# The attention mask of the deep stream: written into the score banks by ScalarE, where TensorE multiplied it in

### What is the reference?

```python
def local_attention(q, k, v):
    b, h, n, d = q.shape
    w = WINDOW                      # 32
    ...                             # bq: windows of q; bk2, bv2: the window before and the own one
    mask = (it < jb) | (it > jb + w) | (jb == -1)
    sim = jnp.einsum('bhwie,bhwje->bhwij', bq, bk2) * QK_SCALE
    sim = jnp.where(mask, -jnp.finfo(sim.dtype).max, sim)
    attn = jax.nn.softmax(sim, -1)
    out = jnp.einsum('bhwij,bhwje->bhwie', attn, bv2)
    return out.reshape(b, h, n, d)
```

### What was edited?

A new slot, `mk`, stands behind `ot` 0. In it ScalarE copies the mask (bfloat16, broadcast over heads and both banks) into the 128 x 1024 of `pair`. TensorE's first score matmul waits for the semaphore of that copy, `masked`, where it waited for `lot`, and accumulates onto what ScalarE wrote; the two identity matmuls are gone. So that matmuls with `start=False` accumulate, two matmuls with zeros open the banks once ahead of the stream, and the `pv` matmuls set `start` only at `c == 0`.

```diff
-            ("ot", -3, 0), ("shift", 1, 0), ("fres", -9, 0), ("sim", -2, 0), ("ad", 0, 2),
+            ("ot", -3, 0), ("mk", -2, 0), ("shift", 1, 0), ("fres", -9, 0), ("sim", -2, 0), ("ad", 0, 2),
...
             elif kind == "sim":
                 if k == 0:
                     pe.wait_ge(s["ring_ev"], SLACK + ring_no(L, ("tr", J, 3)) + 1)
-                    pe.wait_ge(s["lot"], SLACK + T)
-                    if J == 0:
-                        pe.wait_ge(s["blk"], SLACK + DEEP)
-                    for par in range(2):
-                        pe.matmul(ps[4 + par][:, :], identb[:, :],
-                                  maskb[:, 0 if t else 1, :, :].rearrange("p h j -> p (h j)"),
-                                  start=True, stop=False)
+                    pe.wait_ge(s["masked"], SLACK + T + 1)
+                    carry_wait(pe)
...
                             mm = pe.matmul(ps[4 + par][32 * w:32 * w + 32, 64 * c:64 * c + 64], q, keys,
-                                           start=False, stop=(c == 7))
+                                           start=False, stop=(c == 7), skip_group_check=True)
...
                                            ptl[lo:lo + 64, c, 32 * w:32 * w + 32],
-                                           vals[lo:lo + 64, g // 2, 64 * c:64 * c + 64], start=True, stop=True)
+                                           vals[lo:lo + 64, g // 2, 64 * c:64 * c + 64], start=(c == 0),
+                                           stop=(c == 7), skip_group_check=True)
...
+            elif kind == "mk":
+                act.wait_ge(s["lot"], SLACK + T)
+                if J == 0:
+                    act.wait_ge(s["opened"], SLACK + 1)
+                act.activation(pair[:, :].rearrange("p (a h j) -> p a h j", a=2, h=8),
+                               maskb[:, 0 if t else 1, :, :].unsqueeze(1).to_broadcast([128, 2, 8, 64]), ACT.Copy)\
+                   .then_inc(s["masked"], 1)
...
             deep_pe(pe, Y)
+            pe.wait_ge(s["blk"], SLACK + DEEP)
+            for par in range(2):
+                mm = pe.matmul(ps[4 + par][:, :], zerob[:, 0:128], zerob[:, :], start=True, stop=True)
+            mm.then_inc(s["opened"], 1)
             stream(pe, stream_pe)
```

More of the change, by code:

```diff
@@ L1483 @@
 mixed rk rk_mm ksq rv v_mm mu xs lblk uw qk_mm rope ring_ev ring_mm lcen sim lot lo_mm ly n2 sq lex n2c rs tabs
-lnn rs0 nt ad lmx lsm lrc fh f_mm fblk fy gelu xs_ffn xf0 consts""".split()
+masked opened lnn rs0 nt ad lmx lsm lrc fh f_mm fblk fy gelu xs_ffn xf0 consts""".split()
 def constants():
```

### What does the profiler show before the change?

The page is one execution under the profiler, slowest core; times in us unless marked ns, Lnnn a source line. Parts: engine busy times, 40 slices in busy tenths (PEclk is TensorE's granted clock), DMA queues, the critical chain, the costliest instruction groups (busy, mean ns, idle before and its releaser), DMA issues. The chain is left out here.

```text
span 3443.1 us, 94265 instructions
## 1 busy us (share of the span) xinstructions
PE 3086.1 (90%) x35940; PEld 1722.9 (50%) x35940; DVE 2036.1 (59%) x3914; ACT 1579.5 (46%) x2852; POOL 1501.9 (44%) x1277
## 2 busy tenths in 40 slices
PE   6849989689499999896999999999999999999996
PEld 4524435255244444353555555555555555555554
DVE  5742225355322222256877787777777777777783
ACT  2512225256122222254656565665566566556563
POOL 4714432122144444335544554544454455454551
PEclk8869999699699999998999999999999999999998
DMA  2011100000344444201112112111211111111110
GB/s 70 1 38 38 56 19 1 0 0 1 85 128 110 123 117 118 56 1 38 33 28 51 46 27 52 34 40 28 51 40 33 37 48 39 29 45 46 33 27 32
DMA packets 57720, 154.70 MB, mean 45 GB/s; under 512 B 13281, under 2 KB 28290, under 8 KB 49634
## 3 DMA queue, kind: packets, MB, share of 16 engines
q1 hardware_dynamic: 57314, 149.01, 17.1%
HBM read 95.94 MB, written 2.69 MB: 29 GB/s over the span
## 5 line engine op out<-in xcount | busy, mean ns | idle before, releaser
L1289 POOL TENSOR_TENSOR arena<-arena 128x512 f32<-128x512 f32 x384 | 488.2, 1271 | 782.7 <-DVE arena L1232 782.7
L1177 ACT ACTIVATE arena<-ps 128x512 f32<-128x512 f32 x960 | 561.1, 595 | 310.6 <-PE ps L1017 145.3
L791 POOL TENSOR_TENSOR arena<-arena 128x512 f32<-128x512 f32 (+1 forms) x288 | 364.5, 1265 | 436.7 <-DVE arena L765 405.4
L765 DVE TENSOR_TENSOR arena<-ps,arena 128x512 f32<-128x512 f32 (+1 forms) x288 | 199.0, 691 | 581.7 <-PE ps L629 579.5
L1010 PE MATMUL ps<-arena 128*128 128x512 f32 x768 | 414.1, 621 | 58.7 <-DVE arena L1232 31.7
L670 ACT ACTIVATE arena<-ps 128x512 f32<-128x512 f32 (+1 forms) x288 | 171.8, 597 | 600.8 <-PE ps L627 600.8
L1293 POOL TENSOR_TENSOR arena<-arena,rs 128x512 f32<-128x512 f32 x384 | 400.9, 1044 | 69.5 <-DVE rs L1216 69.5
L1203 DVE TENSOR_REDUCE n<-arena 128x8 f32<-128x512 f32 x384 | 256.8, 669 | 193.3 <-ACT arena L1149 193.2
L1149 ACT ACTIVATE arena<-ps 128x512 f32<-128x512 f32 x384 | 228.8, 596 | 236.0 <-PE ps L1010 235.4
L627 PE MATMUL ps<-arena 128*128 128x512 f32 (+1 forms) x576 | 296.5, 596 | 20.0 <-DMA arena<-cw_M 20.0
L635 PE MATMUL ps<-arena 128*128 128x512 f32 (+1 forms) x576 | 293.0, 596 | 8.6 <-POOL arena L791 8.6
(11 more groups left out here) (190 smaller groups left out, 4798.3 us busy)
## 6 DMA issues: line engine op xcount, KB each, us to landing
arena<-arena SPq DMA_DIRECT2D x384, 128.0 KB, 2.5
arena<-cw_M SPq DMA_DIRECT2D x32, 768.0 KB, 5.5
arena<-cw_M SPq DMA_DIRECT2D x32, 512.0 KB, 6.1
arena<-in_Wqkv SPq DMA_DIRECT2D x36, 256.0 KB, 2.9
arena<-cw_M SPq DMA_DIRECT2D x8, 1024.0 KB, 7.8
arena<-cw_M SPq DMA_DIRECT2D x32, 256.0 KB, 5.6
arena<-in_M2gu SPq DMA_DIRECT2D x48, 128.0 KB, 2.1
arena<-in_Wlo SPq DMA_DIRECT2D x6, 512.0 KB, 3.9
```

Of the source, the lines that this page charges most:

```text
L791: pool.tensor_tensor(hid[0:ch[k], st % 3, :], gup[0:ch[k], st % 2, :], cwb[r][0:ch[k], j * BT:(j + 1) * BT], ALU.mult).then_inc(s["hid"], 1)
L1177: act.activation(dst, src, ACT.Copy).then_inc(s["ring_ev"], 1)
L1289: pool.tensor_tensor(u, u, ww[:, k, :], ALU.add).then_inc(s["ad"], 1)
```

### What were the times without the change?

| | |
|---|---|
| time, median of 3 (lowest to highest) | 3455.46 us (3442.15 to 3458.17) |
| profiled execution, its own time | 3444.89 us |
| its span in the trace | 3443.1 us |
| TensorE busy | 3086.1 us (90%) |
| VectorE busy | 2036.1 us (59%) |
| ScalarE busy | 1579.5 us (46%) |
| GpSimd busy | 1501.9 us (44%) |
| mean granted TensorE clock | 0.944 of full speed |

### What did the forecast say?

The prediction took the chain through TensorE at the scores to bound the kernel: 96 tiles x 1.3 us later start, matmul saving included, = 125 us on 3455 gives 3580 us, range 3530 to 3635.

### Did it help?

The kernel now needs 5.1% more time.

The changed kernel takes 3624.54 us (median of 6 runs, 3617.47 to 3633.39), the kernel before 3449.7 us (median of 6). The ratio is 1.0512, 95% interval 1.0488 to 1.0535: 175 us more. The profiled executions differ by about the same, 3621.8 against 3443.1 us of span.

The account below looks back on a forecast made before the run.

Parts of the forecast that it names:

- The chain runs through TensorE at the scores, so a change there goes to the end.: TensorE, transposes to projection: nothing waits for another engine, delays move what follows; removing mask matmuls saves 0.43 us per tile, 41 us.
- TensorE has nothing to do between the transposes and the scores, so it waits out the eviction and then the write: 1.3 us later per tile, 125 us.: TensorE before the scores: 0.60 us eviction, then 1.06 us mask write, start them 1.3 us later, saving included; 125 us.
- ScalarE's own extra microsecond is harmless: ScalarE: the mask write's own 1.06 us otherwise costs nothing, since ScalarE waits for the projection next.
- The sum: Whole stream: 96 x 1.3 = 125 us added to 3455 gives 3580 us, with no amount for a lower clock.
- Pauses of TensorE may lower its clock.: TensorE pausing in every tile: a lower granted clock was allowed for by a wider range upwards, without its own size.
- The strongest way to the other side: TensorE after the scores: pause hidden in a later wait for VectorE, only 41 us saving remains, 3414 us; chance of faster 0.06.

### Why was the prediction right, and where its size was short?

The change made the kernel 175 us slower, 3624.5 against 3449.7 us (ratio 1.0512, 1.0488 to 1.0535); 3580 us had been predicted. The main cause is the place of ScalarE's mask write in its program order, and not the write as such: it stands behind the eviction of the output transposes that TensorE does right ahead of the scores. With the same write moved ahead of two evictions, and all else as in the changed kernel, the time was 3436.5 us, 0.9963 of the kernel before (0.9946 to 0.9979).

- *The chain runs through TensorE at the scores, so a change there goes to the end.* Right. With the mask matmuls taken out of the kernel before and nothing in their place it took 48 us less; the prediction had 96 x 0.43 = 41 us for the same step.
- *TensorE has nothing to do between the transposes and the scores, so it waits out the eviction and then the write: 1.3 us later per tile, 125 us.* Right in mechanism and size. The start of the scores moved back by 1.34 us on the mean, 1.34 x 96 = 129 us. The mask write took 1.02 us where 1.06 had been estimated. In the turn at 2580 us of the changed kernel the banks were free at 2580.29, the eviction began at 2581.35, the write at 2581.84 and the scores at 2582.96. The Trainium skill, "TensorE: Matmul & The Clock Gate", section "Architectural detail: the array is 16× 32×32, not 1× 128×128", says that ScalarE is a strict first-in, first-out engine; the trace agrees, the write being held 1.55 us behind evictions with its banks already free.
- *ScalarE's own extra microsecond is harmless.* Right: with the write moved ahead of two evictions, ScalarE still spent that time in every tile, and the kernel was no slower than before.
- *The sum stopped at the wait; a lower clock was only named as a reason for a wider range.* This is the step that was short. The term that it left out measured about 50 us: in 31 of 82 turns the granted clock fell to its lower level (0.50) right behind the pause, and the stretch from the scores to the end of their second half took 4.59 us there and 3.20 elsewhere. The start gives 129 us, the clock 50 and longer gaps between the matmuls of that stretch (7.0 us in 82 turns against 1.4) some 7; less some 5 us for the rest of the turn that makes 181. The two profiled executions differ by 179 us and the medians by 175, and the time lies within the range of 3530 to 3635 us but near its upper end. With six unused matmuls in the pause, the scores started as late but the lower clock fell into none of 82 such stretches. Of that only 20 us reached the time, 3604.2 us: more gaps between the score matmuls took 17 us back, and slightly later starts and longer turns the rest.
- *Pauses of TensorE may lower its clock.* Right for the longer pause: with 1.65 us per tile the mean granted clock between 1700 and 3300 us was 0.96, against 0.99 before; with pauses of about 0.8 us (the write cut to 16 columns, 3496.9 us) it was 0.99. The Trainium skill, "TensorE: Matmul & The Clock Gate", section "A second HAM failure mode: psum-queue depth-cycling", says of another kernel that frequent short idle times between groups of matmuls made the clock swing between its two levels; the trace with the longer pauses agrees.
- *The strongest way to the other side: the pause is hidden in a later wait for VectorE.* It did not occur; the part of the turn behind the scores took 14.68 us against 14.72 before.

The write cut to 16 columns in its place splits the wait: it took 3496.9 us, 1.0133 of the kernel before. So about 50 of the 175 us are the wait for the eviction ahead of the write and for a copy of 0.18 us, net of the matmuls saved (the scores start 0.50 us later per tile than before), and the rest is the length of the write and the clock that longer pauses cost.

### What carries over to other kernels?

Work that is moved from the bottleneck to an engine with time to spare costs by what stands ahead of it in that engine's order and by when its result is needed, and its length counts only where the bottleneck waits for it: the same 1.02 us copy made this kernel 5.1% slower in one slot and 0.4% faster in another. Look up when its inputs are ready (here 1.55 us before it ran) and put it there. When a wait is added to TensorE in every round of a loop, look at the granted clock behind it as well: here it added some 40% to the price of the wait (50 on 129 us).

### What did the hardware show unexpectedly?

With a pause of 1.65 us in a turn of about 20, and TensorE busy in nearly all the rest, the granted clock dropped to 0.50 behind the pause in 31 of 82 turns; with pauses of 0.8 us it did so in none.

Gaps of up to 1.26 us appeared between the matmuls from the first score to the last, with no wait that the profile shows. In 82 turns there were 7 of them in the kernel before (1.4 us in all), 8 in the changed kernel (7.0 us), 14 with the mask write moved ahead of two evictions (11.8 us), 18 with the write cut to 16 columns (15.0 us), 28 with the pause filled with matmuls (21.4 us) and 9 in the kernel before without mask matmuls (3.7 us). Most return at the same matmul of the same tile in several layers, the stream being a loop over the layers. In the five kernels other than the one before, all 77 end 1.2 to 1.6 us after a 16 KB packet has landed on the DMA queue that the profile marks as "instruction". That TensorE waits there for its program code is what this points to; no run here shows it.
